# A mixture-of-experts stage whose activations are turned two tiles behind and whose down products run three tiles behind

**Profile.** How to read it: one execution, slowest core, us unless ns; L and a number is a source line. 1 busy time by engine, 2 the same in 40 slices (tenths; PEclk the granted TensorE clock), 3 DMA queues, 4 the chain that set the end, 5 groups by cost and what they waited for, 6 DMA issues and landing times.

```text
span 530.4 us, 9547 instructions
## 1 busy us (share of the span) xinstructions
PE 475.4 (90%) x3210; PEld 418.9 (79%) x3210; DVE 323.0 (61%) x826; ACT 214.5 (40%) x546; POOL 224.9 (42%) x191
## 2 busy tenths in 40 slices
PE   3999999999999999998897799899997886899943
PEld 2699999994899999985687667699797865678822
DVE  5965672575546762486655578735547567387735
ACT  1670000653440002456466266743622223367621
POOL 2605774900007770732325135704237067447650
PEclk9999999999999999998998699999999887999995
DMA  8998004000000003212000000000041212322125
GB/s 302 309 303 279 7 1 150 0 1 1 0 1 2 1 1 106 96 39 88 1 1 1 1 2 0 1 2 1 1 177 55 58 42 68 90 78 69 42 48 203
DMA packets 19182, 34.89 MB, mean 66 GB/s; under 512 B 5250, under 2 KB 14596, under 8 KB 18496
## 3 DMA queue, kind: packets, MB, share of 16 engines
q1 hardware_dynamic: 14528, 28.05, 16.7%
q0 software_dynamic: 2336, 4.46, 2.5%
q10 hardware_dynamic: 2272, 1.77, 1.0%
HBM read 28.97 MB, written 16.45 MB: 86 GB/s over the span
## 4 chain that ended last, share of the span: by engine, by line
PE 75%; DVE 10%; ACT 5%; issue 3%; DMA 2%; POOL 2%; DVEq 1%; POOLq 0%; SPq 0%; ACTq 0%
PE bank L788 20%; PE bank L751 4%; PE bank L887 4%; PE bank L889 3%; PE bank L888 3%; PE bank L757 3%; PE bank L851 3%; PE bank L1092 3%; PE bank L825 3%; PE bank L735 3%; PE bank L1244 3%; PE bank L1107 2%; PE bank L801 2%; PE bank L776 2%; PE bank L1235 1%
## 5 line engine op out<-in xcount | busy, mean ns | idle before, releaser
L571 POOL TENSOR_TENSOR ring<-band,pw 128x640 f32<-128x640 f32 x54 | 85.0, 1601 | 108.9 <-PE bank L788 91.6
L788 PE MATMUL bank<-ring,G 128*128 128x128 f32 x960 | 107.5, 275 | 0.0
L788 PEld LDWEIGHTS bank<-ring,G 128*128 128x128 f32 x960 | 107.4, 192 | 0.0
L571 DVE TENSOR_TENSOR ring<-band,pw 128x640 f32<-128x640 f32 x42 | 58.5, 1426 | 12.5 <-PE bank L788 12.5
L700 POOL DMA_INDIRECT y_hbm<-ys,y_row x39 | 38.7, 991 | 27.3 <-ACT ys L1600 14.9
L684 POOL DMA_INDIRECT rows_hbm<-xn_tm,slot x32 | 31.3, 979 | 40.9 <-DVE slot L2105 31.8
L1285 ACT ACTIVATE A<-bank 128x512 f32<-128x512 f32 x12 | 7.2, 598 | 92.0 <-PE bank L788 92.0
L2245 DVE TENSOR_TENSOR hb<-bank,b 128x512 f32<-128x512 f32 x39 | 26.9, 690 | 13.8 <-PE bank L889 10.4
L1584 ACT ACTIVATE sil<-hb 128x256 f32<-128x256 f32 x39 | 16.3, 418 | 32.8 <-DVE hb L2245 32.7
L1643 DVE COPY A<-bank 128x512 f32<-128x512 f32 x12 | 8.3, 692 | 34.8 <-PE bank L788 34.8
L651 POOL TENSOR_TENSOR xl<-xnT,xh 128x512 fp32r<-128x512 f32 x8 | 10.7, 1340 | 34.2 <-ACT xh L1285 34.2
(11 more groups left out here) (300 smaller groups left out, 1115.4 us busy)
## 6 DMA issues: line engine op xcount, KB each, us to landing
rows_hbm<-in_pad SPq DMA_DIRECT2D x16, 651.8 KB, 16.9
rows<-rows_hbm SPq DMA_DIRECT2D x39, 66.0 KB, 2.0
W1r<-in_W SPq DMA_DIRECT2D x8, 256.0 KB, 2.8
b<-in_b SPq DMA_DIRECT2D x1, 2048.0 KB, 8.8
band<-in_band SPq DMA_DIRECT2D x4, 480.0 KB, 8.1
band<-in_band SPq DMA_DIRECT2D x1, 1920.0 KB, 7.6
W<-in_W SPq DMA_DIRECT2D x1, 1024.0 KB, 4.8
y_in<-y_hbm SPq DMA_DIRECT2D x4, 256.0 KB, 7.0
```

What stands on the lines that cost most here:

```text
L571: return eng.tensor_tensor(ring[:, (layer * NG + g) % RING].rearrange("p k (c w) -> p k c w", c=GC), band[:, g].unsqueeze(2).to_broadcast( ...
L788: ins = pe.matmul(p[:, i * P:(i + 1) * P], G[:, g, kh * B:kh * B + P], ring[:, (layer * NG + g) % RING, kh], start=(kh == 0), stop=(kh == ...
```

**Timings so far.**

- time, median of 3 executions: 532.28 us (529.76 to 537.39)
- profiled execution: time, span of its trace: 532.19 us, 530.4 us
- mean granted TensorE clock: 0.958
- busy in the span: PE, DVE, ACT, POOL: 475.4, 323.0, 214.5, 224.9 us
- last stage: first stretch begins, second begins, last scatter begins (us from the start): about 428, 455, 512

**Computes.**

```python
logits = jnp.einsum('bsd,de->bse', x, Wg) + bg
topk_vals, topk_idx = jax.lax.top_k(logits, K)              # K = 2
topk_w = jax.nn.softmax(topk_vals, axis=-1)
one_hot = jax.nn.one_hot(topk_idx, n_experts, dtype=x.dtype)
weights_per_expert = jnp.einsum('bske,bsk->bse', one_hot, topk_w)
h = jnp.einsum('bsd,edf->bsef', x, W1) + b1                 # 128 -> 2 x 256
a, g = jnp.split(h, 2, axis=-1)
act = jax.nn.silu(a) * g
expert_out = jnp.einsum('bsef,efd->bsed', act, W2) + b2     # 256 -> 128
...
return jnp.einsum('bse,bsed->bsd', weights_per_expert, expert_out)
```

**Patch.** Activations are turned two tiles behind the up product instead of three, and the down product runs three tiles behind instead of five. TensorE and ScalarE follow the new order, and so does the order in which the eight PSUM banks are handed out; VectorE's and GpSimd's lists stay the same.

```diff
-TURN_LAG, DOWN_LAG = 3, 5
+TURN_LAG, DOWN_LAG = 2, 3
```

**After the run.** Change in run time: +3.1%.

With the shorter distances the kernel takes 547.67 us (median of 4 runs, 547.00 to 549.42) against 532.08 us (529.76 to 537.39): the ratio is 1.0311, with a 95% interval of 1.0274 to 1.0348. It is slower, by about 15.6 us. The profiled execution took 549.42 us, its span is 547.6 us (530.4 us before).

A forecast was written before the change was run, and what follows sets the result against it. The prediction took the last stage's steady part as bound by TensorE (busy 29.2 of 30 us). Its terms, -2.6 + 2.9 + 1 = about +1.3 us, gave 533.5 us, between 529.5 and 538.5.

The forecast's parts named there:

- The end came 2.6 us nearer: Drain of the last stage: two sends move ahead of it, so the last scatter comes 2 x 1.28 = 2.6 us sooner.
- The first stretch: Start of the last stage, waiting for VectorE: up(4) and up(5) come later, so what follows starts 2 to 3 us later.
- VectorE's placing of the other tiles: In the first stretch: hb(5) moves from 437.38 to about 439.3, and the placing, begun at 438.52, with it: +1.9 us.
- The second stretch: Last stage after the 24 transposes: VectorE's index work and the low halves, absorbed before, cost about 1 us of TensorE waits.
- its strongest rival: Second stretch: TensorE's turns hit tight slack in every tile, 0.35 us each, 39 tiles cost 13 us: 545 us; chance 0.06.

**Why the prediction was wrong.**

The forecast was 533.5 us, within 2% of before; measured were 547.67 us against 532.08, slower by 3.1%. Point by point:

- **The end came 2.6 us nearer: right.** Two scatters at 1.28 us each were to move ahead of the drain. From the last up product to the last scatter the kernel took 9.96 us before and 7.41 after, 2.55 us less.
- **The first stretch: the mechanism was right, the size too small.** The turn of tile 1 did move ahead of up(4), and VectorE's placing of the other tiles came later, by 3.6 us after up(0) (13.64 us instead of 10.08) where 1.9 were forecast. TensorE's wait behind it was 5.33 us instead of 4.92. From up(0) to the 24 filling transposes the stretch took 28.51 us instead of 24.10, +4.4 where 2 to 3 were given. (The 24 matmuls there, which the prediction called transposes, are fillers of the identity with itself.) Part of it goes with the clock: after a wait of 1.26 us a 512-column matmul took 0.63 us instead of 0.39, and over the first 14 us the granted clock was 0.88, against 1.00 before. Of the kernels of the experiments, the one that had a low clock there too (0.74) took 33.4 us from up(0) to up(9), like the changed kernel's 33.3; the five at full clock took 29.9 to 31.6, 1.0 to 2.7 over the 28.9 of before. No run changed the clock alone.
- **The second stretch: this is the step that failed.** The sum gave about 1 us of TensorE waits for all its 30 tiles, for index work and low halves, and nothing for a loss in every tile. From up(9) to up(38) it took 56.71 us instead of 44.30, 12.4 us more. The prediction named a loss in every tile as its strongest rival (0.35 us in each, 545 us; counted with 39 tiles, though the stretch has 30) and gave it a chance of 0.06. The size was near what came, 0.36 us per tile in the last eighteen, but the cause it named, the turns, is only a part: with the turns back at three tiles and the down products at four the kernel still took 545.1 us. Left out were the wait of the down product for the copy on ScalarE and what TensorE's sequencer has to do behind a late wait.

The kernel before shows already how tight it would be. Its down products came two iterations behind the turn. In its timeline, with one iteration between them as now, the tile turned at 497.95 would have had its copy, begun at 499.31, done 0.15 us after the next iteration's down product begins (in the tiles beside it, between 0.15 us after and 0.11 us before):

```profile
497.95 0.38 PE L1235 MATMUL bank<-ident,act 128*128 128x128 f32 x2
...
499.31 0.37 ACT L1285 ACTIVATE actT<-bank 128x256 f32<-128x256 f32 x1
...
499.53 0.61 PE L1244 MATMUL bank<-W,actT 128*128 x4
```

**The main cause, as the runs show it:** with the turn at two tiles and the down product at three, the last eighteen tiles of the second stretch run at the pace of a loop of two tiles through the queues of VectorE, ScalarE and TensorE and through TensorE's sequencer, not at that of TensorE's work. One round: bias (hb, 0.69 us on VectorE), SiLU (0.42) and the copy of an earlier turned tile behind it on ScalarE (0.37), 1.42 us from the bias's start to the copy's end; 0.23 us to the down product; 0.2 us to the register load of the next expert's number; 0.77 us from there to the up product; 1.1 us to the next bias. That is 3.74 us for two tiles, where they took 2.72 us before if no gather (the transposes that bring in four more tiles' rows) came between; on the average of those eighteen tiles it is 3.83 against 3.12 us. Taken apart: with TensorE taking a fixed expert's weights for each tile, so without the register load and the address sums behind it, the kernel took 536.5 us, a ratio of 1.0112 instead of 1.0311, and two tiles without a gather took 3.08 us. With that and the copy moved ahead of the SiLU, two such tiles took 2.86 us and the last eighteen tiles 28.4 us, against 28.1 before and 34.5 with the change alone; the whole kernel took 537.1 us, as other parts of the loss stay. Less came from moving the copy alone (542.1 us) or from moving the load ahead of the turn (540.8). Neither distance is harmless by itself: with turn and down at two and four the kernel took 543.1 us, with three and four 545.1. No run fixed the experts at the old distances; there TensorE's idle time in front of the up products of the last eighteen tiles was 0.7 us in all, so the load can have cost little.

The register load takes its time for a single number. The trace has 0.30 us for the instruction and 0.8 us from its start to the matmul that needs it. The Trainium skill gives a floor of about 600 ns for a `tensor_load` (DMA: Bandwidth & Descriptors, "Latency and other measured facts"); the instruction alone measures half of that here, and the whole way to the matmul more.

That the copy stood behind a SiLU is the order of ScalarE's list: its input was there at 499.32, and it ran at 500.30, right behind the SiLU. The Trainium skill says of ScalarE and VectorE that their queues are strictly first in, first out (TensorE: Matmul & The Clock Gate, "Architectural detail: the array is 16× 32×32, not 1× 128×128"); the trace agrees, with 0.98 us between the two times.

**What stays open:** the first eleven tiles of the second stretch lost 6.0 us, and 4.0 us are left with load and order mended. There TensorE waits in the changed kernel for VectorE's index work (0.50 and 1.32 us) and then runs for some 3 us at the 1.2 GHz level, which it did not before behind a single long wait of 1.18 us. The low clock alone isn't the reason: with only the copy moved, and with only the load moved, the granted clock stayed at 1.00 in these tiles, and they still took 20.5 and 20.2 us, 4.3 and 3.9 more than before. With load and order mended, the turns there waited 3.3 us for VectorE's product, where it was 1.2 us before. No run moved the index work, so the parts of the wait and of the clock aren't shown.

**What to carry to other kernels.**

The distance between stages of a software pipeline must, as this case shows, cover the whole round through the engines' queues, with what stands ahead in each queue and what the sequencer does behind a wait, not only the operations themselves. Write down the loop (from a result to the same result some tiles later) and divide by its tiles: if that comes near the busiest engine's time per tile, a shorter distance is paid in every tile, while what it saves in the drain is paid out once (here 12.4 us in the second stretch, a part of it from index work, against 2.6). Look for register loads and other sequencer work behind waits: in this kernel they were hidden only as long as the waits were over early.

**What the runs showed of the hardware.**

The register load on TensorE cost little while its sequencer was ahead (at most 0.7 us idle in front of the up products of the last eighteen tiles before), and the same load lay open once the sequencer had waited: with it and its address sums gone, the last eighteen tiles of the changed kernel fell from 34.5 to 30.1 us. A matmul's busy time did not show it: TensorE read 28.4 of 30 us busy with 157 instructions, where it had read 29.2 with 192, at a granted clock of 1.00 in both.
